# Filling mixture-of-experts slots by a one-hot table and gathered rows; a float32 shared expert; the split of experts 6 and 7 among the first blocks

## The chip, the cores and the metric

The kernel runs on one core of one Trainium2 chip. The metric is the device time of the whole program in microseconds (us); three runs of the kernel before stand below, and the median counts. The engines are PE (TensorE), DVE (VectorE), ACT (ScalarE), POOL (GpSimd) and SP (SyncE, which here only starts DMAs).

## The reference

32 images of 96x96x3 are cut into 16x16 patches (1152 tokens of 256 features), embedded, and sent through one attention layer and one mixture-of-experts layer, with residuals:

```python
h = patches(x) @ W_proj.T + b_proj + pos_emb            # 32 x 36 tokens, 256 features
h = h + attn(layernorm(h))                              # 16 heads, causal, weights 1 + s + s*s/2
x2 = layernorm(h)
scores = softmax(x2 @ gate_w.T)                         # 8 experts, the best 2 taken
y = sum over e of comb[:, e] * (silu(x2 @ w1[e]) * (x2 @ w3[e])) @ w2[e]      # hidden 704
out = h + y + (silu(x2 @ sw1) * (x2 @ sw3)) @ sw2       # the shared expert, hidden 384
```

## The kernel before, in words

Tokens are handled in 9 tiles of 128. Matmuls at float32 quality are done as three float16 passes (`passes`, L903 to L907): every operand is kept as a high and a low float16 half. ACT writes the high half (`split_hi`, L230), DVE the low half (`split_lo`, L234). All waits are written out by hand with semaphores, and each engine runs its instructions strictly in the order of its own block, so the order of the code is the order of the work.

**Attention stage.** PE computes projections, scores and values in 11 groups of three images. In the same loop the weights of experts 0 to 5 are loaded by SP in chunks of up to 384 KB into three staging buffers (`load_chunk`, L214) and split by ACT and DVE (L232, L236). Meanwhile POOL writes padding rows into the DRAM tensor `slots_x` (L369, 9 DMAs, 3200 slots of 265 words), and zeroes the spare rows of the output (L370).

**Second norm stage.** For each tile DVE adds the attention output to the residual (L577), takes the moments (L581, L585), ACT the square root (L411), DVE the reciprocal and the normalised rows (L589, L593). PE turns the rows (`x2t`, L1037); ACT copies them in float32 for the router (L497) and as a high half (L498), DVE writes the low half (`x2_lo`, L686). The shared expert's weights are split here too (`shared_hi`, `shared_lo`). PE computes the router logits (L1043).

**Routing and shared expert stage.** DVE picks the two experts of each token (`choose_experts`, L724), writes the scores and the token number behind each row (`slot_weights`, L748), counts (`count_tokens`) and computes for each token its two slots (`place_tokens`, L776 to L787). Slots are grouped by expert and padded so that each block of 128 slots, 25 in all, has one expert. PE runs the shared expert tile by tile: `s_up` (12 matmuls of 384 columns), `s_turn` (3 transposes of the hidden layer), `s_down` (9 matmuls of 256 columns). ACT and DVE split experts 6 and 7 between the tiles (`LATE_CHUNKS`). POOL scatters every tile's rows into `slots_x` twice, 18 indirect DMAs (L377). When all 18 have landed, SP reads the scores and token numbers back (`meta`, L289) and loads the rows of blocks 0 and 1 into the two halves of `xblk` (L292). In PE's order `bx(0)`, the transposes of block 0's rows (L1098), stands before the last `s_down`. The expert blocks begin when the last `y_add` (L816) is done.

**Expert blocks.** PE's order for block b is `up(b)` (24 matmuls of 352 columns), `bx(b+1)` (transposes of the next block's rows), `down(b-1)` (18 matmuls of 256 columns), `bturn(b)` (6 transposes of the hidden layer, L1133). DVE's is `mul(b)` (L856), `bx_lo(b+1)`, `y_ev(b-1)` (L864, the expert's output times the slot's score, into `ysb`), `h_lo(b)` (L869 to L873). SP loads the rows of block b+2 as soon as `bx(b)` has read its half of `xblk`. POOL adds each block's result to the output rows by an indirect DMA with an add (L387), one per block, after `y_ev`, and after the block's forerunner has landed. The lines that matter for POOL's and SP's order:

```python
with sp.Fori(0, (BLOCKS - 3) // 2) as i:                      # SP, L295
    for a in (0, 1):
        sp.wait_ge(s("bx_tr"), 2 * i + a + 1)
        load(2 * i + a + 2, a)
for b in range(BLOCKS):                                       # POOL, L383
    if b:
        pool.wait_ge(s("acc_add"), 16 * b)
    pool.wait_ge(s("by_ev"), b + 1)
    pool.indirect_dma_start(acc, ..., ysb[:, b % 2, :], None, compute_op=ALU.add)
```

## Time and profile before

| what | value |
|---|---|
| runs of the kernel before | 384.36, 388.79, 389.58 us; median 388.79 us |
| the profiled execution | 385.3 us, span 383.6 us, mean granted PE clock 0.914 |
| PE busy | 313.9 us, 82% of the span |
| DVE, ACT, POOL busy | 220.0, 161.5, 77.9 us |
| first instruction of `up(0)` | 203.37 us from the span's start |
| one block of the expert loop | 6.67 us |

The profile is of one execution; its own time is 1.7 us above its span. Busy time counts how long an engine's instructions ran; the granted clock is the share of PE's full speed that it was given, 0.5 being the lower of its two levels (1.2 GHz) and 1.0 the upper (2.4 GHz).

### The profile page before, as it was taken

Reading aid. Unit: us, or ns where it says so; the run is one execution under the profiler, and the core shown is the slowest. Engines: PE = TensorE matmul, PEld = TensorE weight load, DVE = VectorE, ACT = ScalarE, POOL = GpSimd, SP = SyncE. Lnnn points to the kernel's source line nnn. Section 1 sums busy time; section 2 is a strip of 40 time slices with the busy share of each in tenths; the row PEclk is TensorE's granted clock in tenths of the full one; section 3 lists DMA queues with packets and bytes.
Section 4 is the critical chain, followed back from the end, with each engine's and each line's share of the span. In section 5 each row is a group of like instructions: output and inputs, shape, how many; then the busy total and the mean of one; then the engine's idle time right before and its main releaser. Section 6 shows DMA issues by size and latency. Waiting matters only on the chain.

```text
span 383.6 us, 8358 instructions
## 1 busy us (share of the span) xinstructions
PE 313.9 (82%) x2716; PEld 236.1 (62%) x2717; DVE 220.0 (57%) x538; ACT 161.5 (42%) x383; POOL 77.9 (20%) x129
## 2 busy tenths in 40 slices
PE   4399677687676676897837999999999999999982
PEld 3278466576555466574523677777777777777751
DVE  0257768999999598896721444444344444444440
ACT  0113378978989354454411333323232332323220
POOL 5500010100110000057700112213131221313131
PEclk9879868998999786899866999999999999999997
DMA  7940046766665220338950122322313232221212
GB/s 255 393 163 2 1 158 211 227 218 202 188 223 159 73 82 3 113 110 254 292 91 28 29 41 41 41 41 30 52 27 43 39 41 41 37 45 27 29 14 27
DMA packets 27762, 39.24 MB, mean 102 GB/s; under 512 B 5984, under 2 KB 20192, under 8 KB 27616
## 3 DMA queue, kind: packets, MB, share of 16 engines
q1 hardware_dynamic: 19696, 25.42, 22.7%
q0 software_dynamic: 5456, 9.25, 11.8%
q10 hardware_dynamic: 2592, 4.33, 3.1%
q8 instruction: 11, 0.18, 0.2%
q14 instruction: 7, 0.06, 0.1%
HBM read 28.57 MB, written 10.42 MB: 102 GB/s over the span
## 4 chain that ended last, share of the span: by engine, by line
PE 51%; DVE 19%; DMA 11%; POOL 5%; issue 5%; ACT 4%; SPq 1%; ACTq 1%; POOLq 0%; DVEq 0%
PE bank L905 14%; PE bank L907 13%; PE bank L906 13%; DMA stage<-in_L_ffn_w 5%; PE bank L1133 5%; POOL slots_x L377 5%; DVE experts L236 3%; DMA hres<-in_pos 3%; PE bank L917 2%; DVE experts L637 2%; DVE stats L581 2%; PE bank L1098 1%; DVE experts L624 1%; DVE hres L577 1%; DMA slots_x<-xh,slot 1%
## 5 line engine op out<-in xcount | busy, mean ns | idle before, releaser
L905 PE MATMUL bank<-experts,fw 128*128 x350 | 104.8, 299 | 3.7 <-DVE fw L873 1.9
L906 PE MATMUL bank<-experts,fw 128*128 x350 | 104.4, 298 | 0.0
L907 PE MATMUL bank<-experts,fw 128*128 x350 | 104.3, 298 | 0.0
L387 POOL DMA_INDIRECT out<-fw,meta x25 | 38.8, 1553 | 149.1 <-DVE fw L864 149.1
L856 DVE SCALAR_TENSOR_TENSOR fw<-bank,fw 128x352 f32<-128x352 f32 x50 | 26.2, 524 | 51.9 <-ACT fw L550 51.9
L550 ACT ACTIVATE fw<-bank 128x352 f32<-128x352 f32 x50 | 23.1, 463 | 62.1 <-PE bank L907 62.1
L905 PEld LDWEIGHTS bank<-experts,fw 128*128 128x128 f16 x350 | 34.4, 98 | 20.7 <-issue 10.0
L907 PEld LDWEIGHTS bank<-experts,fw 128*128 128x128 f16 x350 | 34.4, 98 | 12.5
L906 PEld LDWEIGHTS bank<-experts,fw 128*128 128x128 f16 x350 | 34.4, 98 | 11.3
L555 ACT ACTIVATE fw<-bank 128x512 f16<-128x512 f32 x25 | 14.9, 597 | 57.8 <-PE bank L1133 57.8
L917 PE MATMUL bank<-experts 128*128 128x256 f32 x108 | 29.0, 427 | 5.2 <-DMA experts<-in_w_proj 5.2
L377 POOL DMA_INDIRECT slots_x<-xh,slot x18 | 20.0, 1109 | 59.8 <-DVE slot L787 54.7
L236 DVE SCALAR_TENSOR_TENSOR experts<-stage,experts 128x704 f16<-128x704 f32 (+3 forms) x32 | 28.6, 900 | 5.2 <-ACT experts L232 5.2
L232 ACT ACTIVATE experts<-stage 128x704 f16<-128x704 f32 (+3 forms) x32 | 26.0, 815 | 8.0 <-DMA stage<-in_L_ffn_w 7.9
L869 DVE SCALAR_TENSOR_TENSOR fw<-bank,fw 128x512 f16<-128x512 f32 x25 | 17.3, 691 | 20.4 <-ACT fw L555 20.4
L864 DVE TENSOR_SCALAR fw<-bank,wts 128x256 f32<-128x256 f32 x25 | 12.1, 483 | 28.2 <-PE bank L907 25.6
L917 PEld LDWEIGHTS bank<-experts 128*128 128x128 f32 x108 | 22.8, 219 | 8.7 <-issue 4.8
L442 ACT ACTIVATE experts<-bank,one 108x432 f32<-108x432 f32 x44 | 23.8, 638 | 1.6 <-PE bank L966 1.6
L637 DVE SCALAR_TENSOR_TENSOR experts<-experts,amask 108x432 f32<-108x432 f32 x44 | 23.7, 599 | 1.1 <-ACT experts L442 1.1
L369 POOL DMA_DIRECT2D slots_x<-xh x9 | 6.9, 771 | 83.7 <-PE bank L966 83.7
L1133 PE MATMUL bank<-ident,fw 128*128 128x128 f32 x150 | 21.9, 282 | 0.9 <-DVE fw L856 0.9
L577 DVE SCALAR_TENSOR_TENSOR hres<-bank,hres 128x256 f32<-128x256 f32 x18 | 7.4, 412 | 20.5 <-POOL hres L358 15.3
(179 smaller groups left out, 586.4 us busy)
## 6 DMA issues: line engine op xcount, KB each, us to landing
stage<-in_L_ffn_w SPq DMA_DIRECT2D x24, 352.0 KB, 3.7
experts<-in_patches SPq DMA_DIRECT2D x9, 384.0 KB, 10.4
fw<-slots_x SPq DMA_DIRECT2D x25, 128.0 KB, 2.1
slots_x<-xh POOLq DMA_DIRECT2D x8, 397.5 KB, 4.8
stage<-in_L_ffn_w SPq DMA_DIRECT2D x8, 384.0 KB, 3.7
xh<-in_L_ffn_w SPq DMA_DIRECT2D x6, 352.0 KB, 3.6
xh<-in_L_ffn_w SPq DMA_DIRECT2D x6, 256.0 KB, 2.8
hres<-in_pos ACTq DMA_DIRECT2D x3, 384.0 KB, 11.5
```

What stands on the lines that cost most here:

```text
L232: nc.scalar.activation(dst, staged(c, late)[:, 0:size], ACT.Copy, scale=WS).then_inc(s("w_hi"), 1)
L236: nc.vector.scalar_tensor_tensor(dst, staged(c, late)[:, 0:size], WS, hi, ALU.mult, ALU.subtract).then_inc(s("w_lo"), 1)
L377: pool.indirect_dma_start(slots_x, bass.IndirectOffsetOnAxis(slot[:, k, T:T + 1], 0), xh2[:, T, :], None).then_inc(s("scat"), 16)
L387: pool.indirect_dma_start(acc, bass.IndirectOffsetOnAxis(meta[:, b, E:E + 1].bitcast(I32), 0), ysb[:, b % 2, :], None, compute_op=ALU.add) ...
L442: nc.scalar.activation(probs[0:GT, a, 4 * r:4 * r + 4, :], bank[2 + r][0:GT, 0:4 * GT].rearrange("p (h q) -> p h q", h=4), ACT.Square, bia ...
L637: v.scalar_tensor_tensor(pr, pr, 1.0, amask[0:GT, :].unsqueeze(1).to_broadcast([GT, 4, GT]), ALU.add, ALU.mult).then_inc(s("a_rdy"), 1)
L856: ins = v.scalar_tensor_tensor(hid[:, i * HALF:(i + 1) * HALF], bank[2 * i + 1][:, 0:HALF], 1 / (XS * WS), gate[:, i * HALF:(i + 1) * HALF ...
L905: t.matmul(psum, stat(0), lo, start=first, stop=False)
L906: t.matmul(psum, stat(0), hi, start=False, stop=False)
L907: return t.matmul(psum, stat(1), hi, start=False, stop=last)
L917: ins = t.matmul(bank[4 + T % 2][:, 0:D], px[:, T, k * P:(k + 1) * P], wproj_in[:, k * D:(k + 1) * D], start=k == 0, stop=k == PDC - 1)
L1133: ins = t.transpose(bank[4 + k // 4][0:m, (k % 4) * P:(k % 4 + 1) * P], hid[:, k * P:k * P + m], ident[:, :])
```

## The change

Rows are no longer scattered to slots. DVE builds, for each of the 18 pairs of a tile and a choice, a one-hot matrix of the place within a block (`hot_p`) and a table of the block (`rhs_b`) that carries the token number plus one and the score; PE multiplies them, 18 accumulating float32 matmuls of 50 columns (`slot_table`), and DVE reads off for each slot its row (`row_of`) and its weight (`wts`). Normalised rows go to DRAM in token order (`x2d`), and POOL gathers each block's rows by an indirect DMA from there. The shared expert works in float32 without halves; its up projection gives the hidden layer already turned, so `s_turn` is gone. Experts 6 and 7 are split in blocks 0 to 5. PE's blocks 1 to 8, DVE's 0 to 6 and ACT's 0 to 5 are written out, the rest loops as before.

```diff
 # SP
-            sp.wait_ge(s("scat"), 16 * 2 * TILES)
-            sp.dma_start(meta[:, :, :], slots_x...).then_inc(s("meta_in"), 16)
-            load(0, 0)
-            load(1, 1)
-            with sp.Fori(0, (BLOCKS - 3) // 2) as i:
-                for a in (0, 1):
-                    sp.wait_ge(s("bx_tr"), 2 * i + a + 1)
-                    load(2 * i + a + 2, a)
+            for i, w in enumerate((sw1, sw3)):
+                sp.dma_start(shared_w[:, i * DC * SHID:(i + 1) * DC * SHID]..., w...).then_inc(s("shared_in"), 16)
             for e in range(6, 8):
                 for c in range(6):
+                    if (e, c) == (6, 2):
+                        sp.wait_ge(s("g_mm"), TILES)
                     load_expert_chunk(sp, e, c)
 # POOL
-            for i, a in enumerate(range(0, BLOCKS, 3)):
-                pool.wait_ge(s("s_mm"), 4 * (i + 1))
-                pool.dma_start(sv[:, a:a + k, :], xh2[:, 0:k, :]).then_inc(s("zero_done"), 16)
             for T in range(TILES):
-                for k in range(2):
-                    pool.indirect_dma_start(slots_x, bass.IndirectOffsetOnAxis(slot[:, k, T:T + 1], 0),
-                                            xh2[:, T, :], None).then_inc(s("scat"), 16)
+                pool.wait_ge(s("xh2_s"), T + 1)
+                pool.dma_start(x2d[tokens(T), :], xh2[:, T, :]).then_inc(s("x2_out"), 16)
+            def gather(b):
+                pool.indirect_dma_start(xblk[:, b % 2, :], None, x2d,
+                                        bass.IndirectOffsetOnAxis(row_of[:, b:b + 1], 0)).then_inc(s(f"x_in{b % 2}"), 16)
+            pool.wait_ge(s("x2_out"), 16 * TILES)
+            pool.wait_ge(s("row_s"), 1)
+            gather(0)
+            gather(1)
             pool.wait_ge(s("acc_init"), 16 * TILES)
             for b in range(BLOCKS):
+                if b + 2 < BLOCKS:
+                    pool.wait_ge(s("bx_tr"), b + 1)
+                    gather(b + 2)
                 if b:
                     pool.wait_ge(s("acc_add"), 16 * b)
                 pool.wait_ge(s("by_ev"), b + 1)
                 pool.indirect_dma_start(acc, ..., ysb[:, b % 2, :], None, compute_op=ALU.add)...
 # ACT: x2_hi, shared_hi, g_hi and the late expert_hi of the shared stage go;
+            for b in range(6):
+                silu(b)
+                bx_hi(b + 1)
+                for e, c in LATE[2 * b:2 * b + 2]:
+                    expert_hi(act, e, c)
+                h_hi(b)
 # DVE: x2_lo, shared_lo, slot_weights, g_lo, slot_scores and the late expert_lo go;
+            def tabulate():
+                step(v.scalar_tensor_tensor(gate_b, slotf..., 1 / P, bidx..., ALU.mult, ALU.is_ge))      # 468 columns
+                step(v.tensor_reduce(blks, gate_b[:, :, 1:], AX.X, ALU.add))                              # 450
+                step(v.scalar_tensor_tensor(place, blks, -float(P), slotf, ALU.mult, ALU.add))            # 18
+                step(v.tensor_tensor(gate_b[:, :, 0:BLOCKS], gate_b[:, :, 0:BLOCKS], gate_b[:, :, 1:], ALU.subtract))
+                for k, w in enumerate((w_1, w_2)):
+                    v.tensor_tensor(rhs_b[:, half, :, 0], gate_b[:, half, 0:BLOCKS], tok1..., ALU.mult)   # 225
+                    v.tensor_tensor(rhs_b[:, half, :, 1], gate_b[:, half, 0:BLOCKS], w..., ALU.mult)      # 225
+                for j in range(J):
+                    v.tensor_scalar(hot_p[:, j, :], places, place[:, j:j + 1], None, ALU.is_equal).then_inc(s("hot_s"), 1)
             choose_experts()
             g_mul(0)
-            slot_weights()
             count_tokens()
+            place_tokens()
+            tabulate()
             shared_tile(0)
-            place_tokens()
+            blocks_experts()
             shared_tile(1)
-            blocks_experts()
+            rows_of_slots()
-            for b in range(3):
+            for b in range(7):
                 mul(b)
                 bx_lo(b + 1)
+                if b < 6:
+                    expert_lo(dve, *LATE[2 * b])
                 if b:
-                    y_ev(b - 1, (b - 1) % 2, None)
+                    y_ev(b - 1, (b - 1) % 2, 16 * (b - 2) if b > 2 else None)
+                if b < 6:
+                    expert_lo(dve, *LATE[2 * b + 1])
                 h_lo(b)
 # PE: s_up
-                    for k in range(DC):
-                        ins = passes(bank[2 * (T % 2) + i][:, 0:SHID], lambda h: x2T[:, T, h, k, :], ...)
+                    for m in range(SHC):
+                        for k in range(DC):
+                            ins = t.matmul(bank[2 * (T % 2) + i][:, m * P:(m + 1) * P], shared_w[:, o:o + P], x2T[:, T, k, :], ...)
 # PE: s_down
-                    ins = passes(bank[4][:, 0:D], lambda h: shid[:, h, k, :], ...)
+                    ins = t.matmul(bank[4 + 2 * (T % 2)][:, 0:D], shid[:, T % 2, k, :], shared_w[:, o:o + D], ...)
+            def slot_table():
+                for j in range(2 * TILES):
+                    pe.wait_ge(s("hot_s"), j + 1)
+                    ins = t.matmul(bank[5][:, 256:256 + 2 * BLOCKS], hot_p[:, j, :], rhs_b[:, j]..., ...)
             for T in range(TILES):
                 if T + 1 < TILES:
                     s_up(T + 1)
-                if T:
-                    s_down(T - 1)
-                s_turn(T)
-            bx(0, 0, 16)
-            s_down(TILES - 1)
+                if T == 1:
+                    slot_table()
+                if T == TILES - 1:
+                    bx(0, 0, 16)
+                s_down(T)
```

## Rows read from the trace of the kernel before

**Rows 1.** Page, part 4: shares of the chain that ended last, by engine.

```profile
PE 51%; DVE 19%; DMA 11%; POOL 5%; issue 5%; ACT 4%; SPq 1%; ACTq 1%; POOLq 0%; DVEq 0%
```

**Rows 2.** Chain of waits in order of time, 189 to 204 us: start, length, what.

```profile
189.65 5.15 DMA slots_x<-xh,slot
...
202.27 1.10 issue
203.37 0.47 PE bank L905
```

**Rows 3.** Windows: stretch, its us, busy per engine, PEclk, DMA share, GB/s.

```profile
105.00:119.00 14.00, 9.75 (x198) 8.25 (x196) 13.71 (x30) 12.49 (x28) 1.11 (x2) 1.00 0.70 219
...
132.00:154.00 22.00, 16.70 (x107) 14.44 (x105) 18.41 (x60) 11.12 (x33) 0.00 (x0) 0.73 0.14 39
...
190.00:199.00 9.00, 1.48 (x12) 1.16 (x12) 3.20 (x7) 1.34 (x3) 1.02 (x1) 0.76 0.67 145
...
203.00:210.00 7.00, 6.38 (x26) 3.51 (x26) 0.52 (x1) 0.90 (x3) 0.00 (x0) 0.62 0.05 19
...
231.00:371.00 140.00, 140.00 (x1051) 102.11 (x1049) 61.44 (x146) 44.16 (x125) 32.54 (x21) 1.00 0.25 37
```

**Rows 4.** Timeline of one block: start, us, engine, line, operation, idle before.

```profile
302.10 0.38 PE L1098 MATMUL bank<-ident,fw 128*128 128x128 f32 x2
...
304.75 0.48 DVE L864 TENSOR_SCALAR fw<-bank,wts 128x256 f32<-128x256 f32 x1 [1.11 <-PE bank L907]
...
306.00 1.55 POOL L387 DMA_INDIRECT out<-fw,meta  x1 [5.17 <-DVE fw L864]
...
308.77 0.38 PE L1098 MATMUL bank<-ident,fw 128*128 128x128 f32 x2
```

**Rows 5.** L387 and L377, indirect DMAs: POOL's ns, landing min/median/max.

```profile
L387 POOL DMA_INDIRECT out<-fw,meta x25: 1542/1550/1612, 219.1 to 377.4; - x25
...
DMA to landing us min/median/max: 3.6/3.8/3.9
...
L377 POOL DMA_INDIRECT slots_x<-xh,slot x18: 956/960/1535, 165.9 to 189.7; - x18
...
  issue: 5.2, 17
...
DMA to landing us min/median/max: 3.4/4.5/6.0
```

**Rows 6.** L292, SP's load of a block's rows, 128 KB: issue ns, landing.

```profile
L292 SPq DMA_DIRECT2D fw<-slots_x x25: 332/333/1752, 195.2 to 349.2; - x25
...
DMA to landing us min/median/max: 2.0/2.1/3.9
```

**Rows 7.** Timeline, DVE, one tile of the second norm.

```profile
149.49 0.15 DVE L589 RECIPROCAL rstd<-std 128x1 f32<-128x1 f32 x1
...
150.54 0.41 DVE L686 SCALAR_TENSOR_TENSOR xa<-bank,xa 128x256 f16<-128x256 f32 x1
150.86 0.17 DVE L585 BATCH_NORM_AGGREGATE mv<-stats 128x2 f32<-128x6 f32 x1
151.39 0.16 DVE L589 RECIPROCAL rstd<-std 128x1 f32<-128x1 f32 x1 [0.36 <-ACT std L411]
```

**Rows 8.** Chain of waits: float32 matmuls, float32 transposes at full clock.

```profile
28.03 2.61 PE bank L917 x12
...
217.79 0.81 PE bank L1133 x6
```

**Rows 9.** Timeline, PE, first and last of 12 passes of s_up.

```profile
185.90 0.33 PE L905 MATMUL bank<-shared_w,xa 128*128 128x384 f16 x1
...
187.69 0.33 PE L907 MATMUL bank<-shared_w,xa 128*128 128x384 f16 x1
```

**Rows 10.** Waits between 60 and 119 us: who, for whom, total, times, longest.

```profile
DVE experts L236 <- ACT experts L232: 2.2, 5, 1.2
```

**Rows 11.** Timeline, DVE, an operation on 200 columns.

```profile
210.83 0.36 DVE L850 TENSOR_TENSOR ob<-meta,ob 128x200 f32<-128x200 f32 x1
```

More of the change, by code:

```diff
@@ L35 @@
 BLOCKS = (2 * TOK + E * (P - 1)) // P
-SLOTS = BLOCKS * P
 W1, W3, W2, WEXP = 0, DC * HID, 2 * DC * HID, 2 * DC * HID + HC * D
-ROW = D + E + 1
 SW = 2 * DC * SHID + SHC * D
 STAGE = 3 * D
-LATE_CHUNKS = ((), (0,), (1, 2), (3, 4), (5, 6), (7, 8), (9, 10), (11,), ())
+LATE = [(e, c) for e in range(6, 8) for c in range(6)]
 WS, XS, HS = 256.0, 256.0, 16.0
@@ L60, in sem @@
             return ctx.enter_context(nc.semaphore(name))
-        slots_x = nc.dram_tensor("slots_x", [SLOTS, ROW], F32, kind="Internal").ap()
+        x2d = nc.dram_tensor("x2d", [TOK + P, D], F32, kind="Internal").ap()
         acc = out
@@ L222, in load_expert_chunk @@
         def load_expert_chunk(eng, e, c):
-            split = e * 6 + c - 2 + (4 if is_late(e) else 0)
-            if isinstance(e, int) and e == 0 and c < 3:
-                split = None
-            elif isinstance(e, int) and e == 6 and c < 3:
-                split = (40, 38, 39)[c]
-            load_chunk(eng, c, is_late(e), expert_chunk(e, c)[2], split)
+            load = None if isinstance(e, int) and e == 0 and c < 3 else e * 6 + c - 2
+            load_chunk(eng, c, is_late(e), expert_chunk(e, c)[2], load)
         def split_hi(act, dst, size, c, late, count):
@@ L349, in _ @@
             for t in range(TILES):
-                nc.gpsimd.memset(thr[:, t:t + 1], float(P * t))
-            for b in range(BLOCKS):
+                nc.gpsimd.memset(thr[:, t:t + 1], float(P * t) if t else -1.0)
+            for b in range(BLOCKS + 1):
                 nc.gpsimd.memset(bidx[:, b:b + 1], float(b))
-            nc.gpsimd.iota(tokid[:, :], pattern=[[P, TILES]], base=0, channel_multiplier=1).then_inc(s("tok_i"), 1)
+            nc.gpsimd.iota(places.bitcast(I32), pattern=[[1, P]], base=0, channel_multiplier=0)
+            nc.gpsimd.iota(tok1.bitcast(I32), pattern=[[P, TILES]], base=1, channel_multiplier=1)
+            step(nc.gpsimd.iota(pad1.bitcast(I32), pattern=[[0, 1]], base=TOK + 1, channel_multiplier=1))
+            nc.gpsimd.tensor_copy(ramp[:, :], ramp[:, :].bitcast(I32)).then_inc(s("ramp_s"), 1)
             pool.wait_ge(s("bias_in"), 16)
@@ L503, in _ @@
                     x2_ev(T - 1)
-                if T % 2 == 0 and T < 8:
-                    shared_hi(act, T // 2)
                 if T + 1 < TILES:
@@ L700, in _ @@
                     ln_stats(T + 1, "2", "op_res")
-                if T:
-                    x2_lo(T - 1)
                 if T + 1 < TILES:
@@ L1049, in _ @@
                 if T >= 2:
-                    pe.wait_ge(s("x2_lo"), T - 1)
+                    pe.wait_ge(s("x2_f"), T - 1)
                 x2t(T)
@@ L1061, in s_up @@
                 for i in range(2):
-                    for k in range(DC):
-                        o = (i * DC + k) * SHID
-                        ins = passes(bank[2 * (T % 2) + i][:, 0:SHID], lambda h: x2T[:, T, h, k, :],
-                                     shared_w[:, 0, o:o + SHID], shared_w[:, 1, o:o + SHID], k == 0, k == DC - 1)
+                    for m in range(SHC):
+                        for k in range(DC):
+                            o = (i * DC + k) * SHID + m * P
+                            ins = t.matmul(bank[2 * (T % 2) + i][:, m * P:(m + 1) * P], shared_w[:, o:o + P], x2T[:, T, k, :],
+                                           start=k == 0, stop=k == DC - 1)
                 ins.then_inc(s("g_mm"), 1)
-            pe.wait_ge(s("w_lo"), 40)
-            pe.wait_ge(s("x2_lo"), TILES)
+            pe.wait_ge(s("shared_in"), 48)
+            pe.wait_ge(s("x2_f"), TILES)
             s_up(0)
@@ L1075, in _, with s_down @@
             t.matmul(bank[5][:, P:P + TILES * E], ones[:, :], selr, start=True, stop=True).then_inc(s("pre_mm"), 1)
-            def s_turn(T):
+            def s_down(T):
                 pe.wait_ge(s("g_mul"), T + 1)
-                if T:
-                    pe.wait_ge(s("g_lo"), T)
-                for k in range(SHC):
-                    ins = t.transpose(bank[6][:, k * P:(k + 1) * P], hid[:, k * P:(k + 1) * P], ident[:, :])
-                ins.then_inc(s("g_tr"), 1)
-            def s_down(T):
-                pe.wait_ge(s("g_lo"), T + 1)
-                if T:
-                    pe.wait_ge(s("y_add"), T)
+                if T >= 2:
+                    pe.wait_ge(s("y_add"), T - 1)
                 for k in range(SHC):
                     o = 2 * DC * SHID + k * D
-                    ins = passes(bank[4][:, 0:D], lambda h: shid[:, h, k, :], shared_w[:, 0, o:o + D],
-                                 shared_w[:, 1, o:o + D], k == 0, k == SHC - 1)
+                    ins = t.matmul(bank[4 + 2 * (T % 2)][:, 0:D], shid[:, T % 2, k, :], shared_w[:, o:o + D],
+                                   start=k == 0, stop=k == SHC - 1)
                 ins.then_inc(s("y_mm"), 1)
@@ L1148, in _ @@
             bturn(0)
-            with pe.Fori(0, (BLOCKS - 3) // 2) as i:
+            for b in range(1, 9):
+                if b == 6:
+                    pe.wait_ge(s("w_lo"), 42)
+                elif b == 7:
+                    pe.wait_ge(s("w_lo"), 48)
+                up(b)
+                bx(b + 1, (b + 1) % 2, 16 * ((b + 1) // 2 + 1))
+                down(b - 1)
+                bturn(b)
+            with pe.Fori(4, (BLOCKS - 3) // 2) as i:
                 for a in (0, 1):
```

189 lines of the change are left out of this document (67 added, 122 removed).

## The prediction

> **What bounds the kernel now.** I read the chain of waits first, then the windows, then the timeline of the places that the diff touches. By the chain PE holds 51% of the span, and DVE 19% [rows 1]. The windows say where: between 231 and 371 us PE is busy 140.00 of 140.00 us at granted clock 1.00 [rows 3]. The expert blocks are pure PE work, one per 6.67 us (302.10 to 308.77) [rows 4]; the other engines have slack there (DVE 61.44 of 140 us, ACT 44.16, POOL 32.54). Ahead of them stands a wait for the scatter: its last DMA goes out at 189.65 and lands 5.15 us later, PE does 1.48 us of work between 190 and 199, and the blocks begin at 203.37 [rows 2, 3]; the first then runs at a low clock (0.62) [rows 3]. From 132 to 154 us, in the second norm, DVE is busy 18.41 of 22 us [rows 3], and it is nearly full in the attention loop (13.71 of 14 us).
>
> So there are two questions: what the front half gains, and whether the blocks stay pure PE work when their rows come by POOL.
>
> **The front half, part by part.**
> *Attention.* POOL's nine padding DMAs go. They share the DMA engines with the weight loads, but DVE waited there for ACT's halves, and so for loads at most, only 2.2 us in 59 us [rows 10]. I take a gain of 1.0; the ends are 0 and 2.2.
> *Second norm.* x2_lo stands between the moments' two steps: the tile goes from reciprocal (149.49) to reciprocal (151.39) in 1.90 us, of which the low half takes 0.32 (150.54 to 150.86) [rows 7]. Eight such intervals give 2.6 us; the shared expert's splits go too, but mostly lay beside ACT's square root. Gain 2.5. The nine writes to `x2d` are issued by POOL, which has nothing else to do then.
> *Shared expert.* An up projection takes 12 passes in 1.95 us (185.90 to 187.69 and one more) [rows 9]. In float32 a matmul is two records: 12 records of 256 columns take 2.61 us, and float32 records with 128x128 weights and 128 columns, as six transposes show, 0.81 us for six [rows 8], 0.118 to 0.135 each. The new s_up is 24 of these, 2.8 to 3.2 us; s_down is 6 records of 256 columns, 1.3 us, for 9 passes of 0.11 and three transposes, 1.35 us. The table is 36 records, 4.3 us. In all from the routing matmuls on: 8 x 2.8 + 9 x 1.3 + 4.3 + 0.2 = 38.6 us of PE, which now stand one behind the other, with no split of experts 6 and 7 between them. DVE's tabulate is about 7 us: an operation on 200 columns takes 0.36 [rows 11], so some 0.6 for each of three on 450, 1.5 for four on 225, 3.6 for 18 of 128 columns, and 0.2. It starts while PE does s_up(1), s_down(0) and s_up(2); PE waits about 1 us for it, the table then goes at PE's pace. The rows of blocks 0 and 1 are gathered some 20 us before bx(0), so the scatter's tail leaves the path. Behind the last s_down come y_add and the 1.10 us up to the first pass [rows 2]. With s_up(0) at the low clock (24 times twice 0.118, 5.7), the routing matmuls (0.6), the 1 us of waiting and 1.6 for the end, the stage is 47.5 us, where it now lasts from 154 to 203.37, 49.4: gain 1.9. At 0.135 per record it is a loss of 2 us, without the wait for the table a gain of 2.9. PE comes there without a pause of nine microseconds, so block 0 should run at full speed: it took 6.0 us for what takes 3.6, gain 2.4.
> *The split in the blocks.* Two chunks per block are 1.7 us of DVE and 1.5 of ACT, for six blocks; DVE is busy 61.44 of 140 us there, ACT less [rows 3]. PE's work hides them: 0; 0.5 per block, 3 us in all, if that cover fails. The loads lead by a block or more.
> Sum of the front: -1.0 - 2.5 - 1.9 - 2.4 = -7.8 us.
>
> **The expert blocks.** Here lies the price. POOL's iteration b issues gather(b+2), waits for y_ev(b), and adds block b's result. In POOL's order gather(b+2) thus stands behind the add of block b-1, which waits for y_ev(b-1), which follows down(b-1), at the end of PE's block b. But bx(b+2) is due in block b+1, right after up(b+1). SP had no such neighbour: it loaded when bx(b) was done, nearly a block earlier. What is queued behind: PE waits at bx, with down and bturn behind it, and the next y_ev behind these. That makes a ring, and its length follows from rows: from bx (302.10) to POOL's start of the add (306.00) is 3.90 us [rows 4], through down, y_ev (304.75, 0.48 long) and 0.77 us until POOL starts; the add keeps POOL 1.55 [rows 5]; between two indirect DMAs in a row lie 0.30 us (5.2 us for 17) [rows 5]; then the gather takes L from its start to its landing. The period is 5.75 + L, and PE's own 6.67 stays the bound only if L is below 0.92 us.
> No row shows a gather. Below: SP's load of the same 128 KB in the same direction, 2.0 us at the least, 2.1 as a rule [rows 6], but POOL's own time for an indirect DMA is 0.96 where SP's issue is 0.33 [rows 5, 6], so 2.7 with that put in. Above: the scatter among the weight loads, 4.5 in the median [rows 5]. The nearest is the add of the same 128 rows on the same queue at the same time of the program, 3.8 [rows 5]; it reads and writes DRAM, and its POOL part is 0.6 longer. I take 3.3. Period 9.05, 2.38 more than 6.67, for the 22 steps from bx(2) to bx(24): +52.4 us. With 2.7 it is +39; with 4.5, +79.
> By the Trainium skill, "DMA: Bandwidth & Descriptors", section "Anatomy of one DMA — SWDGE (gpsimd) path", a DMA of this kind takes about 2.0 us plus the bytes over 436 GB/s, for 131,072 bytes an estimate of 2.3; by that the ring would take 8.05 and the blocks +30 us instead of +52. The rows of POOL's own DMAs, 3.4 us at the least [rows 5], speak for more.
>
> **Total.** The profiled execution took 385.3 us, 1.7 above its span; 385.3 - 7.8 + 52.4 = 429.9. The median of the three runs, 388.79, is 3.5 above that execution, and the other end of the three 0.9 below it; I add 2 for a median: 432 us.
>
> **Rivals.**
> *A gather as quick as SP's load.* Rows 6 speak for it (same bytes, same direction), POOL's 0.96 against it. L between 2.0 and 2.7: +24 to +39, total 404 to 418. Chance 0.11.
> *PE loses its clock in the stalls.* PE would pause 2.4 us in each 9. For it: the pause before block 0 was followed by a granted clock of 0.62 [rows 3]. Against: in the attention loop PE was busy 9.75 of 14 us and held 1.00 [rows 3], and the blocks would be busy 6.67 of 9.05. If bx and down (2.4 us) run at half clock the ring grows by 2.4, 22 times: 485. With half of the blocks hit, about 458. Chance 0.11, from 458 up, slow landings of the gather (L above 4.5) among them.
> The Trainium skill, "TensorE: Matmul & The Clock Gate", section "HAM oscillation — how this bites in real kernels", tells of a loop that falls back to the lower clock at each wait for a DMA, which would be this rival; by it the time would be 485 rather than 432, and the 1.00 of the attention loop, with its own pauses, is the reason for the small chance.
> *Faster: the gathers keep up.* If what counts is only that a gather lands within 0.92 us of POOL's start [rows 4, 5], or that the 0.77 and 1.55 us around the add are not in the ring, the blocks stay at 6.67 and the front's gain remains: 385.3 - 7.8 + 2 = 380. It decides at L = 0.92; every DMA row is at 2.0 or more. Chance 0.04.
> By the same page on DMA, section "Queues, rings and completion order", a DMA's semaphore write lands only after every earlier write of its DMA engine, across queues; the gather's would then wait for the add's, which starts 1.85 us earlier and lands at 3.8. This rules out L under about 1.95, and so the faster case.
> *The front gains nothing.* That change would not do what it says: float32 passes eat what the scatter gave. Then 440 instead of 432, inside the forecast's range.
>
> **How the numbers follow.** The forecast, L from 2.7 to 4.5, has 0.74 and covers 418 to 458 us. The quick gather adds 404 to 418, the clock and slow landings 458 and up, the faster case 380. The range leaves out at most 2 in 10: 407 to 463. A measurement of this kernel can tell some 2% from no change, about 8 us. Faster by over 2%: 0.04. Within: 0.02, for a gather that misses by little. Slower: 0.94.
>
> **What would show it.** Right: between two L1098 transposes of the later blocks about 9 us; PE idle some 2.4 us before them, ended by the gather's DMA; POOL's gather starting 1.85 us after the start of the add, not when bx is done; a granted clock near 1.00 still; blocks beginning near 198 us from the span's start, and a shared expert stage with PE full at float32 pace. Wrong: a period of 6.67 with the gathers landed before up ends; or PE's passes at 0.30 rather than 0.15 us in the blocks; or a start of the blocks behind 205 us, which would say that the table or the float32 passes cost more than their rows.

## The result, and the profile after

The changed kernel takes 458.07 us, the median of four runs (454.55 to 459.81); the kernel before, measured beside it, takes 386.84 us, the median of four (384.36 to 389.58). The ratio is 1.183, with a 95% interval of 1.171 to 1.195: slower by 71 us. The forecast was 432 us in a range of 407 to 463, so the direction and the range hold, and the size is 26 us too small. By the forecast's own division the measured time does not lie in the part with the chance of 0.74 (418 to 458), but at the lower edge of the part from 458 up, which had 0.11. Medians and ranges here are of all runs; the ratios leave out those of a slower state, over 1.5% above the fastest of the same kernel. The profiled execution took 458.76 us, where the forecast's sum for it was 429.9.

From the page of the profile after: busy times, the granted clock in 40 slices, the shares of the chain, and three groups of instructions (line, operation, count, then busy time and mean ns of one, then the idle time before them and what ended it):

```profile
PE 350.4 (77%) x2806; PEld 259.2 (57%) x2807; DVE 218.2 (48%) x534; ACT 155.7 (34%) x361; POOL 82.5 (18%) x140
...
PEclk9689599999978779999998988898978989889795
...
PE 37%; DVE 17%; DMA 17%; issue 12%; POOL 8%; ACT 6%; ACTq 1%; DVEq 1%; POOLq 0%; SPq 0%
...
L354 POOL DMA_INDIRECT out<-fw,row_of x25 | 40.0, 1599 | 182.2 <-DVE fw L806 182.2
...
L1035 PE MATMUL bank<-ident,fw 128*128 128x128 f32 x50 | 10.8, 297 | 39.1 <-DMA fw<-x2d,row_of 39.1
...
L338 POOL DMA_INDIRECT fw<-x2d,row_of x25 | 24.6, 983 | 57.0 <-DMA out<-hres 26.9
```

PE's share of the chain fell from 51% to 37%; DMA's rose from 11% to 17% and POOL's from 5% to 8% [rows 1]. PE sat idle 39.1 us ahead of the transposes of the next block's rows (L1035), until a gather had landed. And the clock in the blocks, 1.00 before [rows 3], shows 8s and 7s among the 9s.

The windows give the stretches (columns as in rows 3): the attention loop, the shared expert with and after the table, and the blocks:

```profile
60.00:119.00 59.00, 40.95 (x804) 34.33 (x804) 57.55 (x122) 55.78 (x117) 0.00 (x0) 1.00 0.55 166
...
165.00:175.00 10.00, 10.00 (x55) 9.44 (x55) 4.58 (x19) 0.60 (x2) 2.01 (x2) 0.66 0.10 28
175.00:190.00 15.00, 15.00 (x115) 14.41 (x114) 3.93 (x8) 1.86 (x4) 0.00 (x0) 1.00 0.11 36
...
221.00:425.00 204.00, 161.33 (x997) 103.39 (x996) 66.08 (x147) 48.72 (x126) 51.35 (x40) 0.89 0.19 35
```

In the 204 us of blocks PE is busy 161.33, at a granted clock of 0.89. Between 231 and 371 us it had been 140.00 of 140.00 at 1.00 [rows 3].

**The ring.** The chain of waits through one block shows why (start, length, what; "issue" is time in which the engine waited for nothing that the profile shows):

```profile
332.38 0.49 DVE fw L806
...
332.92 0.75 issue
333.67 1.59 POOL out L354
335.25 0.30 issue
335.56 2.78 DMA fw<-x2d,row_of
338.33 0.04 issue
338.38 0.44 PE bank L1035 x2
338.81 0.33 issue
339.14 0.28 PE bank L849
339.42 0.12 PE bank L850
...
340.56 0.21 PE bank L850
...
343.22 0.50 DVE fw L806
```

It closes on itself: DVE's `y_ev` (L806), POOL's add (L354), 0.30 us, the gather (L338), `bx` (L1035), `down` (L849 to L851), and `y_ev` again, 10.84 us later. Every link that the prediction named is there with its size: 1.59 for the add (1.55 [rows 5]), 0.30 between two indirect DMAs. Two things are not in the prediction's sum. After `bx` PE stands 0.33 us before the first pass of `down`; and the passes, 0.12 us apart at first, go to 0.21. The timeline shows the turn (start, us, what, and in brackets the idle time before):

```profile
338.38 0.44 PE L1035 MATMUL bank<-ident,fw 128*128 128x128 f32 x2 [1.55 <-DMA fw<-x2d,row_of]
339.14 0.28 PE L849 MATMUL bank<-experts,fw 128*128 x1 [0.33 <-issue]
339.26 0.28 PE L850 MATMUL bank<-experts,fw 128*128 x1
339.38 0.33 PE L851 MATMUL bank<-experts,fw 128*128 x1
339.50 0.42 PE L849 MATMUL bank<-experts,fw 128*128 x1
339.71 0.42 PE L850 MATMUL bank<-experts,fw 128*128 x1
...
343.66 0.31 PE L849 MATMUL bank<-experts,fw 128*128 x1
343.81 0.31 PE L850 MATMUL bank<-experts,fw 128*128 x1
```

From the fourth pass on `down` runs at the lower of the clock's two levels; in the next `up`, at 343.66, the passes stand 0.15 us apart again, the spacing of full speed. So the blocks come in two kinds. The starts of `y_ev` at 312.60, 321.80, 332.38 and 343.22 give a period of 9.20 us where `down` kept its clock, and of 10.58 and 10.84 where it did not. Over 20 periods of the blocks the mean is 10.24; 13 of them lie between 10.4 and 10.95.

**The sum over the profiled execution.** The blocks cost 22 x (10.24 - 6.67) = +78.5 us. `up(0)` starts at 199.03 instead of 203.37 us [rows 2], -4.3, and `up(0)` itself takes 3.6 (199.03 to 202.62) instead of 6.0, -2.4. That gives 385.3 + 78.5 - 6.7 = 457.1 against 458.76 measured.

### The profile page after: what moved, and what is told of

Same layout as the page of the kernel before. It is cut to its first block, busy times and chain, and to the rows that moved or that the text cites. A ratio compares the mean times of both kernels' runs of the same rounds, so it can differ in the third digit from the quotient of the medians.

```text
span 456.8 us, 8316 instructions
## 1 busy us (share of the span) xinstructions
PE 350.4 (77%) x2806; PEld 259.2 (57%) x2807; DVE 218.2 (48%) x534; ACT 155.7 (34%) x361; POOL 82.5 (18%) x140
## 4 chain that ended last, share of the span: by engine, by line
PE 37%; DVE 17%; DMA 17%; issue 12%; POOL 8%; ACT 6%; ACTq 1%; DVEq 1%; POOLq 0%; SPq 0%
DMA fw<-x2d,row_of 14%; PE bank L849 8%; POOL out L354 8%; PE bank L851 7%; PE bank L850 7%; PE bank L1009 5%; PE bank L1029 3%; DVE fw L806 2%; DMA hres<-in_pos 2%; DVE experts L221 2%; PE bank L861 2%; PE bank L1035 2%; DVE experts L595 2%; PE bank L1041 1%; DVE stats L539 1%
## 5 line engine op out<-in xcount | busy, mean ns | idle before, releaser
L849 PE MATMUL bank<-experts,fw 128*128 x350 | 113.6, 325 | 11.3 <-issue 9.4
L850 PE MATMUL bank<-experts,fw 128*128 x350 | 114.1, 326 | 0.0
L851 PE MATMUL bank<-experts,fw 128*128 x350 | 114.0, 326 | 0.0
L354 POOL DMA_INDIRECT out<-fw,row_of x25 | 40.0, 1599 | 182.2 <-DVE fw L806 182.2
L849 PEld LDWEIGHTS bank<-experts,fw 128*128 128x128 f16 x350 | 36.8, 105 | 38.0 <-issue 25.2
L851 PEld LDWEIGHTS bank<-experts,fw 128*128 128x128 f16 x350 | 37.9, 108 | 14.9
L850 PEld LDWEIGHTS bank<-experts,fw 128*128 128x128 f16 x350 | 37.2, 106 | 14.3 <-issue 0.2
L806 DVE TENSOR_SCALAR fw<-bank,wts 128x256 f32<-128x256 f32 x25 | 12.1, 484 | 63.5 <-PE bank L851 63.5
L1035 PE MATMUL bank<-ident,fw 128*128 128x128 f32 x50 | 10.8, 297 | 39.1 <-DMA fw<-x2d,row_of 39.1
L338 POOL DMA_INDIRECT fw<-x2d,row_of x25 | 24.6, 983 | 57.0 <-DMA out<-hres 26.9
L1035 PEld LDWEIGHTS bank<-ident,fw 128*128 128x128 f32 x50 | 5.3, 140 | 47.2 <-DMA fw<-x2d,row_of 47.0
L1009 PEld LDWEIGHTS bank<-xa,shared_w 128*128 128x128 f32 x216 | 28.3, 210 | 0.5
L1009 PE MATMUL bank<-xa,shared_w 128*128 128x128 f32 x216 | 28.5, 293 | 0.0
L769 DVE SCALAR_TENSOR_TENSOR fw<-bank,fw 128x256 f16<-128x256 f32 x25 | 10.6, 424 | 35.6 <-ACT fw L485 35.6
L335 POOL DMA_DIRECT2D x2d<-xh x9 | 4.9, 539 | 121.3 <-DVE xh L551 121.3
```

What stands on the lines that cost most here:

```text
L338: pool.indirect_dma_start(xblk[:, b % 2, :], None, x2d, bass.IndirectOffsetOnAxis(row_of[:, b:b + 1], 0)).then_inc(s(f"x_in{b % 2}"), 16)
L354: pool.indirect_dma_start(acc, bass.IndirectOffsetOnAxis(row_of[:, b:b + 1], 0), ysb[:, b % 2, :], None, compute_op=ALU.add).then_inc(s("a ...
L849: t.matmul(psum, stat(0), lo, start=first, stop=False)
L850: t.matmul(psum, stat(0), hi, start=False, stop=False)
L851: return t.matmul(psum, stat(1), hi, start=False, stop=last)
L1009: ins = t.matmul(bank[2 * (T % 2) + i][:, m * P:(m + 1) * P], shared_w[:, o:o + P], x2T[:, T, k, :], start=k == 0, stop=k == DC - 1)
```

## The experiments

The theory: POOL's in-order queue puts the gather of block b+2 behind the add of block b-1, this makes the ring, and the ring's stalls cost PE its clock in part of the blocks. The rivals: the indirect gather is the slow part; or the loss is the lower clock alone; or something else of the change, in the front half or the split of experts 6 and 7, costs the time. Each diff is against the changed kernel unless another is named.

### The gather ahead of the add, one block earlier (e1)

```diff
             pool.wait_ge(s("acc_init"), 16 * TILES)
+            pool.wait_ge(s("bx_tr"), 1)
+            gather(2)
             for b in range(BLOCKS):
-                if b + 2 < BLOCKS:
-                    pool.wait_ge(s("bx_tr"), b + 1)
-                    gather(b + 2)
+                if b + 3 < BLOCKS:
+                    pool.wait_ge(s("bx_tr"), b + 2)
+                    gather(b + 3)
```

> The changed kernel with one thing moved: POOL gathers the rows of block b+3 before the add of block b, so that the gather of a block no longer stands behind the add whose end it does not need. Theory (a ring of down, y_ev, add and gather, with the clock lost in its stalls): the blocks go back to PE's own 6.67 us at clock 1.00, the mean period falls by 3.57 us in 22 steps, 79 us in all: about 379 us, 1 to 3% under the kernel before. Rival (the gather or its traffic is slow of itself, wherever it is put): period above 7.5 us, over 400 us.

Measured: 383.31 us (378.27 to 384.39, ten runs) against 383.59 before, ratio 0.996 (0.991 to 1.001). One position in POOL's queue is worth 72 us by the ratios, 75 by the medians, the whole slowdown. The window over the blocks:

```profile
260.00:340.00 80.00, 80.00 (x602) 58.48 (x600) 35.30 (x84) 25.42 (x72) 30.77 (x25) 1.00 0.24 40
```

PE is busy 80.00 of 80.00 us at clock 1.00, as in the kernel before. The gathers are no faster: their landing is still 2.8 us in the median, they are only asked for a block sooner. So neither the gather's price nor the split of experts 6 and 7 (between 205 and 230 us PE is busy 25.00 of 25 us at clock 1.00 as well) costs anything once this queue is in order.

### A plain load in the gather's place (e2)

```diff
             def gather(b):
-                pool.indirect_dma_start(xblk[:, b % 2, :], None, x2d,
-                                        bass.IndirectOffsetOnAxis(row_of[:, b:b + 1], 0))...
+                pool.dma_start(xblk[:, b % 2, :], x2d[tokens(b % TILES), :])...
```

> The changed kernel with the gather replaced, at the same place in POOL's order, by a plain POOL load of 128 rows of the same tensor (the rows are those of tile b mod 9, so the experts work on the wrong rows; this part of the computation is changed). Theory: the ring is 5.75 us plus the load's landing. With about 2.3 us it is 8.05; if the shorter stall of 1.4 us still costs the clock, the period is near 10 and the time 450; if the clock then holds, 410. Rival (what costs is that the gather is indirect): below 395 us, period 6.67.

Measured: 451.05 us (448.73 to 451.71), ratio 1.174 (1.165 to 1.182); mean period 9.74. The chain between the add and `bx`:

```profile
332.54 1.04 POOL out L353
333.58 3.46 DMA fw<-x2d
337.04 0.04 issue
337.08 0.44 PE bank L1034 x2
```

The plain load starts 1.04 us into the add instead of 1.89 after its start, but takes 3.46 us instead of 2.78, so `bx` comes 4.54 us after the add's start with it (332.54 to 337.08) and 4.71 with the gather (333.67 to 338.38). That the rows are gathered by index is not what costs: without it the kernel is still 17% slower than the one before, and the rival falls. (The experts work on the wrong rows here, as the expectation says; each load still moves 128 KB.)

### The kernel before, with its row loads behind POOL's add (e4)

```diff
 # against the kernel before; SP's load(b, a) and its loop are taken out
+            def load(b):
+                pool.dma_start(xblk[:, b % 2, :], slots_x[b * P:(b + 1) * P, 0:D])...
 ...
             for b in range(BLOCKS):
+                if b + 2 < BLOCKS:
+                    pool.wait_ge(s("bx_tr"), b + 1)
+                    load(b + 2)
```

> The kernel before, with nothing of the change but the place of the row loads: POOL loads the rows of block b+2 by a plain DMA before the add of block b (and those of blocks 0 and 1 after the scatter), where SP loaded them. Theory (the place in POOL's order makes the ring): period 5.75 plus 2.3 us, or near 10 with the clock lost, so 387 plus 30 to 70: 417 to 457 us. Rival (the slowdown needs the gather, the table or the float32 shared expert): within 8 us of the kernel before.

Measured: 447.96 us (444.23 to 452.65, six runs), ratio 1.158 (1.149 to 1.168); mean period 9.52. Its waits of PE from 221 to 425 us (who, for whom, total, times, longest):

```profile
PE bank L1096 <- DMA fw<-slots_x: 30.7, 22, 1.7
PE bank L903 <- issue: 8.2, 22, 0.4
```

Table, gathers, float32 passes and all else of the change are absent here, and most of the slowdown is there (16% of 18%). Together with the first experiment this shows the cause from both sides: without this place on POOL's queue the slowdown is gone, and with it alone the kernel before slows down. And the second row, idle time behind `bx` and ahead of `down`, is a term that the prediction left out.

### Work for PE in the pause (e3)

```diff
-            def bx(b, a, count):
+            def bx(b, a, count, fill=0):
+                for k in range(fill):
+                    t.matmul(bank[7][:, 256:512], xT[:, 0, 0, :], experts[:, 0:D], start=k == 0, stop=k == fill - 1)
                 pe.wait_ge(s(f"x_in{a}"), count)
 # called with fill=16 from block 2 on
```

> The changed kernel with 16 more matmuls of 256 columns (into an unused half of a PSUM bank, never read) between up and the wait for the next block's rows, from block 2 on, some 1.75 us of work for PE where it now waits. Theory (the stall costs the clock, and so 1.7 us per block beyond the ring itself): the clock stays near 1.00, the period falls from 10.24 to about 8.6 although PE has more to do, and the time falls by some 36 us to 422. Rival (the ring alone sets the time, or the clock falls for another cause): 458 us or, if the added work is on the path, up to 495.

Measured: 441.36 us (438.88 to 444.88), ratio 1.153 (1.144 to 1.162). PE has 352 more matmuls to do and the kernel is some 12 us (by the ratios) to 17 us (by the medians) faster. The window:

```profile
221.00:405.00 184.00, 175.03 (x1312) 124.90 (x1311) 66.37 (x147) 48.68 (x126) 51.34 (x40) 1.00 0.21 39
```

The clock is 1.00 and the periods lie between 9.2 and 9.4, with no second kind. So the two kinds of block are the clock's, and it is the pause that costs it. The lower clock alone is not the loss, though: at full clock the kernel is still 15% slower than the one before, and that rest is the ring. And 422 had been expected, from a ring of 8.5 us; the ring is 9.28, and its waits say what is in it:

```profile
PE bank L850 <- issue: 7.6, 20, 0.5
PE bank L1038 <- DMA fw<-x2d,row_of: 0.6, 3, 0.2
```

### The expert's number read ahead of the wait (e9), and with filler (e5)

In PE's order each `down` begins by reading its block's expert number from memory (`expert_of`), and in the changed kernel this read stands right behind the wait for the rows.

```diff
-            def down(b):
-                e = expert_of(b)
+            def down(b, e=None):
+                e = expert_of(b) if e is None else e
 ...
                     up(b)
+                    e = expert_of(b - 1)
                     bx(b + 1, a, 16 * i + 32)
-                    down(b - 1)
+                    down(b - 1, e)
```

> The changed kernel with nothing but the read of the expert's number for down(b-1) ahead of the wait for the next block's rows (blocks 1 to 22), no added matmuls. Theory (the exposed read is 0.3 to 0.5 us of each period, and the clock another 1.0 on average): the mean period falls from 10.24 to 9.7 or 9.8, the clock stays near 0.89 in the blocks, the time falls from 458 to about 447. Rival (the read is only exposed while the clock is full, or the clock falls more often when the pause shortens): 455 us or more.

> The kernel with the 16 more matmuls per block, in which PE reads the expert's number for down(b-1) ahead of the wait for the next block's rows instead of behind it (blocks 2 to 22). Its forerunner had a period of 9.27 us at full clock, where 5.75 plus the gather's 2.75 gives 8.5, and PE stood still for 0.3 to 0.5 us between bx and down with nothing shown as its releaser. Theory (reading the number is exposed once PE has waited, and is a term of the ring that was left out): the period falls by 0.6 to 0.7 us to about 8.6, the time from 441 to 427. Rival (the pause is something else, as the wake of PE after a DMA): period 9.27 and 441 us as before.

With filler: 428.97 us (426.63 to 433.29), ratio 1.112 (1.105 to 1.119), where 427 was expected; mean period 8.82 instead of 9.28, so the read was worth 0.46 us per block in the profiles, and 0.56 by the medians (12.4 us over 22 steps). Here the filler itself nearly fills PE (169.53 of 174 us).

Without filler: 433.93 us (429.84 to 437.49), ratio 1.119 (1.113 to 1.125). I had expected 447: the read's half microsecond and the same clock loss as before. The gain was 24 us, twice that. Its window, its waits of PE, and two ends of one ring in its timeline:

```profile
218.00:400.00 182.00, 145.76 (x1012) 100.00 (x1011) 68.51 (x151) 50.59 (x129) 52.34 (x42) 0.96 0.22 41
...
PE bank L1035 <- DMA fw<-x2d,row_of: 36.2, 20, 2.2
...
317.06 0.48 DVE L806 TENSOR_SCALAR fw<-bank,wts 128x256 f32<-128x256 f32 x1 [1.40 <-PE bank L851]
323.06 0.44 PE L1035 MATMUL bank<-ident,fw 128*128 128x128 f32 x2 [1.83 <-DMA fw<-x2d,row_of]
...
325.72 0.48 DVE L806 TENSOR_SCALAR fw<-bank,wts 128x256 f32<-128x256 f32 x1 [1.35 <-PE bank L851]
```

Two things are to be seen. From `bx` to `y_ev` it is 2.66 us (323.06 to 325.72), the 2.65 of the kernel before [rows 4], where the changed kernel took 3.22 at full clock (318.58 to 321.80); the ring is 8.66 us, against 5.75 + 2.78 = 8.53 by the prediction's formula with the measured landing. And the clock is 0.96, although PE still pauses 36.2 us in 20 waits: the pauses are as long as before (35.4 us in 20 waits in the changed kernel), only the 0.3 to 0.5 us behind each of them, before `down`, are gone. Most periods are now between 8.6 and 8.8 us, those of `down` at full clock. The blocks in which `down` still lost its clock are those with the four longest pauses of the loop, 1.90 to 2.17 us; those with 1.27 to 1.86 us kept it. In the changed kernel the length does not sort them: `down` kept its clock behind pauses of 2.19 and 1.95 us and lost it behind one of 1.55. The kernels of e4 and e2 fit the reading that the second, small pause is what tips it: they have it too (8.2 us in 22 waits in e4), their longer pauses are shorter than those here (30.7 us in 22 waits in e4), and their clock is lower than here, 0.93 and 0.91 between 221 and 425 us. Each of these is one profile, and taking the small pause away also shortens the ring; why it matters so much, the runs don't show.

### The padding writes put back (e6)

```diff
 # against e1: nine DMAs of POOL in the attention loop, to a DRAM tensor that nobody reads
+            for i, a in enumerate(range(0, BLOCKS, 3)):
+                pool.wait_ge(s("s_mm"), 4 * (i + 1))
+                pool.dma_start(pv[:, a:a + k, :], xh2[:, 0:k, :]).then_inc(s("zero_done"), 16)
```

> The kernel that gathers first, with POOL's nine padding DMAs back (2.9 to 3.3 MB into a tensor that nobody reads, at the places where the kernel before had them). In the traces the attention stage ends 2.9 us earlier without them, where 1.0 was forecast. Theory (they held up the weight loads): the first add of the second norm moves from 129.8 us back to about 133, total 386. Rival (the 2.9 us have another source, such as PE's clock in that stage): it stays at 129.8 to 131, total 383.

Measured: 385.05 us (380.53 to 386.54, ten runs) against 386.16 before, ratio 0.997 (0.993 to 1.002); e1 had 0.996. In its profile the second norm began at 133.60 us, in e1's at 129.79, which looks like 3.8 us for the padding. It is not that simple, and the windows over the attention loop say why. The first is of this kernel, the second of e2 and the third of e10 (further below), both without padding:

```profile
60.00:119.00 59.00, 44.06 (x747) 37.59 (x748) 55.43 (x115) 52.01 (x110) 6.21 (x9) 0.88 0.67 212
```

```profile
60.00:119.00 59.00, 45.11 (x767) 38.87 (x768) 56.20 (x118) 52.68 (x112) 0.00 (x0) 0.88 0.53 160
```

```profile
60.00:119.00 59.00, 44.96 (x738) 38.43 (x739) 54.85 (x114) 51.40 (x109) 0.00 (x0) 0.86 0.51 154
```

Over all twelve profiles the start of the second norm goes with PE's clock in this window. Without padding, 1.00 gives 129.75 to 130.31 us (four profiles), 0.97 gives 129.97, 0.88 gives 131.95 and 132.43, 0.87 gives 133.59 and 0.86 gives 134.07; with padding, 0.91 gives 133.12 and 133.51 and 0.88 gives 133.60. The clock differs between executions of an attention loop that is the same in all kernels without padding. The two groups of e1's runs (378.3 to 379.1 and 383.3 to 384.4) are some 5 us apart, which this would explain, though only one of these runs was profiled. No profile with padding had a clock near 1.00. At an equal clock of 0.88 the one with padding is 1.2 to 1.7 us later than the two without, which is no more than the distance between those at 0.88 and the one at 0.87 without padding; so the price of the padding stays open.

### The table moved behind the next tile (e7), and the wait for the last residual moved (e8)

```diff
 # e7 against e1, DVE
             place_tokens()
-            tabulate()
             shared_tile(0)
-            blocks_experts()
+            tabulate()
             shared_tile(1)
+            blocks_experts()
+            shared_tile(2)
             rows_of_slots()
 # PE
-                if T == 1:
+                if T == 2:
                     slot_table()
 # e8 against e7, PE
-            pe.wait_ge(s("y_add"), TILES)
             pe.wait_ge(s("blk_s"), 1)
 ...
             bx(1, 1, 16)
+            pe.wait_ge(s("y_add"), TILES)
             bturn(0)
```

> The kernel that gathers first, with PE's slot table one tile later (before s_down(2) instead of s_down(1)), and DVE's g_mul(1) ahead of the table's preparation. Theory (PE stood still 0.9 to 1.3 us before the table and then did it and more at half clock, which cost the front half its gain): no pause, clock 1.00 from there on, blocks start 2 to 3.5 us earlier, the median falls from 383 to 380. Rival (PE's own float32 work bounds the stage however it is ordered): at most 1 us.

> As the kernel with the later table, and PE waits for the last y_add only before bturn(0), not before up(0), so that reading the expert's number and up(0) don't stand behind it. Theory: the 1.5 us of pause before up(0) shrink to about 1.0 or less, 0.5 to 1.5 us gained over the kernel with the later table: 379. Rival: the pause is the read of the expert's number alone, no gain.

The changed kernel has two pauses in this stage: PE waits 1.30 us for the first one-hot matrix, after which the table takes 6.04 us at the lower clock, and it waits 1.49 us before `up(0)`:

```profile
163.30 6.04 PE L1041 MATMUL bank<-experts 128*128 128x50 f32 x36 [1.30 <-DVE experts L740]
...
196.08 1.46 PE L1029 MATMUL bank<-shared_w,fw 128*128 128x256 f32 x6
199.03 0.32 PE L849 MATMUL bank<-experts,fw 128*128 x1 [1.49 <-issue]
```

In e7 the table follows `s_up` without a wait, and yet the clock fell during it: it was 0.50 between 170 and 172 us, and the `s_down` behind the table took twice its time.

```profile
165.41 4.57 PE L1044 MATMUL bank<-experts 128*128 128x50 f32 x36
169.78 2.78 PE L1032 MATMUL bank<-shared_w,fw 128*128 128x256 f32 x6
```

In e8 both pauses are gone, the table runs at full clock, and `up(0)` follows the last `s_down` at once:

```profile
165.17 4.12 PE L1044 MATMUL bank<-experts 128*128 128x50 f32 x36
...
190.59 1.46 PE L1032 MATMUL bank<-shared_w,fw 128*128 128x256 f32 x6
192.08 0.32 PE L852 MATMUL bank<-experts,fw 128*128 x1
```

Measured: e7 376.82 us (374.47 to 379.02, six runs), ratio 0.978 (0.972 to 0.983); e8 374.80 us (371.29 to 375.65, six runs), ratio 0.972 (0.967 to 0.978). 380 and 379 had been expected. From the first `s_up` to `up(0)` it is 49.1 us in e1 (148.57 to 197.71), 46.4 in e7 (149.09 to 195.47) and 43.3 in e8 (148.75 to 192.08). The 2.8 us of e7 lie within the 2 to 3.5 that were expected for this stage. The medians gained more, 6.5 us from e1 to e7, but e1's runs spread over 6.1 us (378.27 to 384.39), so how much of it is the edit's isn't shown. Of the 3.1 us between e7 and e8 the edit explains the 1.5 of the pause; the order up to the table is the same in both, so the rest, the clock at the table, differs between executions. e8 is the fastest kernel of this study: 2.8% faster than the kernel before.

### Work for PE in the second norm (e10)

```diff
 # against e8, in the loop over the norm's tiles
                     logits(T - 1)
+                if T >= 4:
+                    for k in range(8):
+                        t.matmul(bank[7][:, 0:D], experts[:, 0:P], experts[:, 0:D], start=k == 0, stop=k == 7)
```

> The best kernel so far (gather first, table later, wait for the residual later) with 8 more matmuls of 256 columns after the logits of each of the last five tiles of the second norm, where PE waits about 1 us per tile and the granted clock falls to half (results never read). Theory: the clock stays up, the last tile's transposes and logits take 1.1 instead of 2.2 us, s_up(0) 2.8 instead of 5.4, and the routing starts about 1 us earlier: 373.5 to 374 against 374.8. Rival (DVE's choice of experts bounds this stretch): no change within 0.5 us.

Measured: 376.26 us (372.22 to 378.12, six runs), ratio 0.975 (0.971 to 0.980), no better than e8. The timeline of PE:

```profile
152.68 2.92 PE L1015 MATMUL bank<-xa,shared_w 128*128 128x128 f32 x24
157.84 0.41 PE L1025 MATMUL bank<-ob,tri 128*128 128x72 f32 x2 [2.24 <-DVE ob L695]
```

The first `s_up` does run at full clock, 2.92 us instead of the 5.47 of e8, and then PE waits 2.24 us for DVE's choice of experts (`ob`). From the first `s_up` to this matmul it is 5.16 us here (152.68 to 157.84) and 5.26 in e8 (148.75 to 154.01): DVE sets the end of this stretch, and a fast PE only waits for it longer.

## Why the forecast's sign held and where its size failed

**The cause: held.** The gather behind the add and the ring are shown by e1 and e4, and the formula of 5.75 + L by e9 (8.66 us measured against 8.53).

**L, the gather's landing: mis-sized.** I took 3.3, nearest to the add's 3.8 [rows 5]; it was 2.8:

```profile
L338 POOL DMA_INDIRECT fw<-x2d,row_of x25: 940/982/1031, 170.8 to 428.0; - x25
...
DMA to landing us min/median/max: 2.7/2.8/3.6
```

That is SP's 2.1 for the same bytes and the 0.63 by which POOL's own part is longer [rows 5, 6], the sum at which I had set the lower end. The difference is -0.52 x 22 = -11.4 us. By the Trainium skill, "DMA: Bandwidth & Descriptors", section "Anatomy of one DMA — SWDGE (gpsimd) path", the estimate had been 2.3; the measured value lies between it and mine. By the Trainium skill, the same page, section "Queues, rings and completion order", a DMA's semaphore write lands only after every earlier write of its DMA engine. In the trace this does not show as a delay: the first gather, at 170.8 us with no add before it, lands after 2.8 us too, and the add, landing 3.8 after its own start, is done 1.9 after that of the gather behind it. By this rule no L under 1.9 is possible, and that no such landing was seen fits it but does not test it.

**The stretch from `bx` to `y_ev`: a term was missing.** I took 3.90 us from `bx` to the add from the kernel before and did not ask what in it is hidden there. The read of the expert number stands in PE's order there too, but PE, busy 140.00 of 140.00 us [rows 3], never stood still for it. Behind a wait that ends late nothing covers it: 0.3 to 0.5 us as idle time, 0.56 in the ring (3.22 against 2.66). With smaller remainders the period at full clock is 9.20 rather than 8.53, 0.67 x 22 = +14.7 us, and so it happened that the missing term and the too large L nearly cancelled: 9.20 against 9.05. The right period for full-clock blocks was no merit of the working.

**"The blocks keep their clock": wrong.** This is the step that failed: the sum has no term for the clock, and the rival of the lost clock had a chance of 0.11. The mean period is 10.24 and not 9.20, 1.04 x 22 = +22.9 us, 13 of 20 blocks having `down` at the lower level, at some 1.5 us each; e3 shows that it is the clock. The rival "with half of the blocks hit, about 458" names the mechanism; that it also names the number is luck in part, since it rests on the two errors above and on 2.4 us for a block that is hit. The reason against it, that the attention loop held 1.00 with PE busy 9.75 of 14 us [rows 3], was a bad one: a busy share says nothing of how the idle time lies. The changed kernel and e9 have nearly the same share (161.33 of 204 and 145.76 of 182 us, 79% and 80%) and clocks of 0.89 and 0.96. By the Trainium skill, "TensorE: Matmul & The Clock Gate", section "HAM oscillation — how this bites in real kernels", a loop falls back to the lower clock at its waits for a DMA; the trace agrees for part of the blocks, at pauses of 1.55 to 1.88 us, not for all: behind one of 2.19 us `down` kept its clock.

**The attention loop, -1.0: not settled.** The second norm began 2.9 us earlier in the profile (130.26 against 133.12), but e6 and the other profiles show that executions of one and the same loop differ by up to 4.3 us with their clock, so that this isn't a measure of the padding.

**The second norm, -2.5: held.** From the first residual to the first `s_up` it took 21.05 us before (133.12 to 154.17) and 18.79 after (130.26 to 149.05), -2.3.

**The shared expert stage, -1.9: wrong in sign, by 2.7 us.** It took 49.98 us after 49.20. The float32 passes were as forecast (`s_up` 2.68 to 2.84, `s_down` 1.30 to 1.46), and so were DVE's 0.65, 0.62 and 0.63 us for the wide operations, 0.39 to 0.40 for the four on 225 columns and 3.61 for the one-hot matrices. What failed is the clock at the table: 1.30 us of waiting where 1 was forecast, then 6.04 us for the table where 4.3 was and 2.89 for the `s_down` behind it where 1.3 was, with a granted clock of 0.66 from 165 to 175 us. With the table moved (e7) the stage is 2.8 us shorter than in e1. That the wait brings the clock down isn't shown: in e7 there is none before the table, and the granted clock of the same stretch was 0.83 all the same, in e8 1.00.

**Block 0 at full clock, -2.4: held** (3.6 us). **The split of experts 6 and 7, 0: held**: in e1 PE has no idle time in these blocks. **The rival "faster, 380"** fell by its own condition: the gather would have had to land within 0.92 us.

In all the sum of 429.9 becomes 458.76 by +1.1 for the front, -11.4 for L, +14.7 for the read and the remainders, +22.9 for the clock, and 1.6 that stay unassigned.

## What to carry to other kernels

When a prefetch is moved to an engine that also carries results out, write down that queue's order and what each entry waits for: a load due in the next block must stand ahead of the wait for the last block's result, and if buffers allow it, one entry earlier is free (383 instead of 458 us here). Price a new pause on PE by more than its length: add the instructions that stood hidden behind it, such as a register read, and what may follow at half clock: here one of 0.33 to 0.5 us in each block, taken out, gave 24 us and not the 11 that its length promised. A step whose duration is taken from a trace in which other work covers part of it must be taken apart before it is put on a critical path.

## What the runs showed of the hardware that I had not expected

- A gather of 128 rows of 1 KB by POOL lands 2.8 us after its start (median of 25) and takes 0.98 us of POOL's time; the first one, with no indirect add ahead of it, took 2.8 to landing too, and 3.0 in e1. A plain load of POOL, 128 KB, issued behind such an add starts 1.04 us into it, not behind its 1.59 us, and landed 3.46 us later in the block shown.
- Two short pauses went with more loss of clock than one: with a pause of 1.27 to 2.17 us alone in each block the clock was 0.96; with one of 1.55 to 2.19 us, two transposes, and a second pause of 0.32 to 0.47 us, 0.89; with matmuls in place of the first pause, 1.00.
- The same attention loop got a granted clock of 0.86 to 1.00 in different executions, and the stage behind it began up to 4.3 us later with it (129.75 to 134.07 us). At the table, behind one and the same order of work, the clock from 165 to 175 us was 0.83 in one profile (e7) and 1.00 in another (e8).
